# Edge counts of a graph kernel: one-hot rows of two edge columns made by one 16-bit compare

### What is the reference?

```python
B, N, D = (16, 2048, 128)
N_EDGES = 524288
M = Bc * Nc
dst = jnp.concatenate([edge_index[1], loops])
e_max = jax.ops.segment_max(e, dst, num_segments=M)
ee = jnp.exp(e - e_max[dst])
denom = jax.ops.segment_sum(ee, dst, num_segments=M)
agg = jax.ops.segment_sum(msg, dst, num_segments=M)
```

### Which lines change?

The one-hot tiles get a last dimension of two, so that element z belongs to column 2b + z. The destinations' parts become bf16 instead of f32 (the values are at most 255), the numbers compared with them are stored twice side by side, and each pair of columns is made by two `tensor_tensor` compares (256 and 512 elements) instead of four `tensor_scalar` ones (twice 128 and 256). TensorE reads stationary and moving operand at a step of two elements. The rings hold 9 pairs instead of 20 columns in the first stage and 20 pairs instead of 40 columns in the second. A pair is made in the portion that holds its first column, and both engines wait once for a pair instead of once for a column.

```diff
--- before.py
+++ after.py
@@ -156,14 +156,15 @@
 
 
     def __init__(self, nc, sb, sem, dst, counts, psum, columns, portions, tag,
-                 ring=20):
+                 ring=9):
         self.nc, self.dst, self.counts, self.psum, self.C, self.portions = nc, dst, counts, psum, columns, portions
-        self.RING = ring
+        self.RING, self.BLK = ring, 2
+        assert columns % self.BLK == 0
         self.raw = sb(f"{tag}_raw", [P, 2, columns], I32)
-        self.part = sb(f"{tag}_part", [P, 2, columns], F32)
+        self.part = sb(f"{tag}_part", [P, 2, columns], BF16)
         self.iotai = sb(f"{tag}_iotai", [P, NHI], I32)
-        self.iota = sb(f"{tag}_iota", [P, NHI], BF16)
-        self.hot = sb(f"{tag}_hot", [P, self.RING, P + NHI], BF16)
+        self.iota = sb(f"{tag}_iota", [P, NHI, self.BLK], BF16)
+        self.hot = sb(f"{tag}_hot", [P, self.RING, P + NHI, self.BLK], BF16)
         self.made = sem(f"{tag}_made")
         self.loaded = sem(f"{tag}_loaded")
         self.split = sem(f"{tag}_split")
@@ -178,7 +179,8 @@
 
     def first(self, dve):
         dve.wait_ge(self.made, 1)
-        self.nc.vector.tensor_copy(self.iota[:], self.iotai[:]).then_inc(self.made, 1)
+        self.nc.vector.tensor_copy(self.iota[:], self.iotai[:].unsqueeze(2).broadcast_to([P, NHI, self.BLK])
+                                   ).then_inc(self.made, 1)
         dve.wait_ge(self.made, 2)
 
     def load(self, sp, i):
@@ -198,17 +200,24 @@
     def make(self, dve, i, k):
 
         for c in self.cols(k):
-            if c >= self.RING:
-                dve.wait_ge(self.counted, self.C * i + (c - self.RING + 1))
-            h = self.hot[:, c % self.RING]
-            self.nc.vector.tensor_scalar(h[:, 0:P], self.iota[:, 0:P], self.part[:, 0, c:c + 1], None, ALU.is_equal)
-            self.nc.vector.tensor_scalar(h[:, P:], self.iota[:], self.part[:, 1, c:c + 1], None,
+            if c % self.BLK:
+                continue
+            blk = c // self.BLK
+            if blk >= self.RING:
+                dve.wait_ge(self.counted, self.C * i + self.BLK * (blk - self.RING + 1))
+            h = self.hot[:, blk % self.RING]
+            low, high = (self.part[:, d, c:c + self.BLK].unsqueeze(1) for d in range(2))
+            self.nc.vector.tensor_tensor(h[:, 0:P], self.iota[:, 0:P], low.broadcast_to([P, P, self.BLK]),
+                                         ALU.is_equal)
+            self.nc.vector.tensor_tensor(h[:, P:], self.iota[:], high.broadcast_to([P, NHI, self.BLK]),
                                          ALU.is_equal).then_inc(self.hot_ready, 1)
 
     def count(self, pe, i, k):
         for c in self.cols(k):
-            pe.wait_ge(self.hot_ready, self.C * i + (c + 1))
-            h = self.hot[:, c % self.RING]
+            blk, z = divmod(c, self.BLK)
+            if z == 0:
+                pe.wait_ge(self.hot_ready, self.C // self.BLK * i + (blk + 1))
+            h = self.hot[:, blk % self.RING, :, z]
             self.nc.tensor.matmul(self.psum, h[:, 0:P], h[:, P:], start=(c == 0),
                                   stop=(c == self.C - 1)).then_inc(self.counted, 1)
 
@@ -689,7 +698,7 @@
         dst, counts = edges
         turns = E0 // 2
         hist = EdgeCount(nc, sb, sem, dst[:, B * COUNT0:], counts, bank[7][:, 0:NHI], COUNT1 // turns, TURN, "cntb",
-                         ring=40)
+                         ring=20)
 
         zeroed = sem("v_zeroed")
         cleared = sem("v_cleared")
```

### What did one profiled run look like?

How to read it: one execution, slowest core, us unless ns; L and a number is a source line. 1 busy time by engine, 2 the same in 40 slices (tenths; PEclk the granted TensorE clock), 3 DMA queues, 4 the chain that set the end, 5 groups by cost and what they waited for, 6 DMA issues and landing times. The chain is left out here.

```text
span 11709.7 us, 84534 instructions
## 1 busy us (share of the span) xinstructions
PE 5363.1 (46%) x20795; PEld 3127.3 (27%) x20795; DVE 4831.0 (41%) x13362; ACT 2011.8 (17%) x3739; POOL 5292.8 (45%) x5293
## 2 busy tenths in 40 slices
PE   0112999999978996888512112121212122121135
PEld 0111666666656772333200000000000000000012
DVE  9996666666657873434211111111111111111168
ACT  0000333333322321111011111111111111111100
POOL 0000111111110004333477777777777777777662
PEclk9755999999989998888756555565556565565568
DMA  0002000000002112332411111111111111111165
GB/s 14 0 0 101 23 23 23 22 21 21 20 19 89 57 52 51 56 58 59 51 34 36 33 36 35 35 39 31 39 32 39 33 36 34 36 39 31 39 168 190
DMA packets 382082, 514.68 MB, mean 44 GB/s; under 512 B 215894, under 2 KB 302735, under 8 KB 357139
## 3 DMA queue, kind: packets, MB, share of 16 engines
q1 hardware_dynamic: 184466, 260.41, 7.9%
q0 software_dynamic: 164992, 77.85, 6.8%
q10 hardware_dynamic: 32256, 171.98, 3.7%
HBM read 249.78 MB, written 263.86 MB: 44 GB/s over the span
## 5 line engine op out<-in xcount | busy, mean ns | idle before, releaser
L1501 POOL DMA_INDIRECT e_row<-rows_dram,e_idx x4096 | 4031.5, 984 | 1264.4 <-issue 1264.4
L1447 PE MATMUL e_bank<-e_hid,e_w 128*128 128x512 f32 x1024 | 592.9, 714 | 4189.1 <-ACT e_hid L1477 4189.1
L1534 DVE COPY e_idx<-e_allidx 128x64 int32 x64 | 13.2, 206 | 4353.4 <-DMA e_row<-rows_dram,e_idx 4353.4
L1447 PEld LDWEIGHTS e_bank<-e_hid,e_w 128*128 128x128 f32 x1024 | 220.7, 223 | 4492.4 <-issue 4492.4
L388 POOL COPY a_xc<-a_xp 128x1573 f32<-128x1573 f32 x104 | 167.7, 1617 | 1224.2 <-PE a_bank L441 1111.7
L205 DVE TENSOR_SCALAR a_cnta_hot<-a_cnta_iota,a_cnta_part 128x256 bf16<-128x256 bf16 x2368 | 693.1, 293 | 0.0
L1485 ACT ACTIVATE e_ex<-e_dx 128x512 f32<-128x512 f32 x64 | 40.3, 630 | 3573.7 <-DVEq L1547 3573.7
L204 DVE TENSOR_SCALAR a_cnta_hot<-a_cnta_iota,a_cnta_part 128x128 bf16<-128x128 bf16 x2368 | 649.6, 274 | 0.0
L397 POOL DMA_INDIRECT xb_dram<-a_so,a_sidx x256 | 251.4, 982 | 813.5 <-DVE a_sidx L664 548.1
L467 PE MATMUL a_bank<-a_taps,a_xt 121*128 121x100 f32 x2704 | 590.9, 360 | 2.0 <-ACT a_xt L531 2.0
L951 POOL DMA_INDIRECT v_dram<-c_td,c_fidx x256 | 251.4, 982 | 736.4 <-DVE c_td L1076 660.8
(11 more groups left out here) (345 smaller groups left out, 10655.0 us busy)
## 6 DMA issues: line engine op xcount, KB each, us to landing
e_row<-rows_dram,e_idx POOLq DMA_INDIRECT x4096
ys_dram<-e_y ACTq DMA_DIRECT2D x64, 1024.0 KB, 4.0
f_ye<-ys_dram SPq DMA_DIRECT2D x64, 1024.0 KB, 4.8
res_dram<-e_st ACTq DMA_DIRECT2D x64, 768.0 KB, 3.3
xb_dram<-a_taps SPq DMA_DIRECT2D x4, 5120.0 KB, 31.1
b_tok<-xb_dram SPq DMA_DIRECT2D x80, 256.0 KB, 2.7
yb_dram<-b_y ACTq DMA_DIRECT2D x80, 256.0 KB, 2.0
x_dram<-a_xs SPq DMA_DIRECT2D x9, 2048.0 KB, 6.3
```

The costliest lines, as they stand in the source:

```text
L1447: mm = nc.tensor.matmul(bank[UPB + n % DNB][:], w2[:, n % NE, f], hid[:, n % 2, f], start=(f == 0), stop=(f == NF1 - 1))
L1501: nc.gpsimd.indirect_dma_start(row[:, s, u], None, rows, bass.IndirectOffsetOnAxis(ap=idx[:, s, u:u + 1], axis=0)).then_inc(gath[s], 16)
```

### What were the times without the change?

| stretch (us from the start) | TensorE busy | VectorE busy | ScalarE busy | GpSimd busy | granted clock |
|---|---|---|---|---|---|
| whole, 11709.7 us | 5363.1 | 4831.0 | 2011.8 | 5292.8 | 0.735 |
| 1219 to 3394, first stage, 2175 us | 1972.38 | 1390.42 | 764.27 | 384.71 | 0.93 |
| 1219 to 1338, one image's patch phase, 119 us | 116.95 | 118.70 | 63.12 | 17.90 | 1.00 |
| 3538 to 4375, experts with counts, 837 us | 796.10 | 680.10 | 267.30 | 0.00 | 0.97 |

### What did the forecast say?

VectorE and TensorE together were taken to pace the first stage's patch phases, TensorE the expert stage. Of 79 us of waits about 50 go, at most 3 in the expert stage: 11703 - 50 is about 11653 us, range 11600 to 11712.

### Faster or slower?

Run time stayed within half a per cent, down by 0.49%.

The changed kernel takes 11648.9 us (median of five runs, 11627.89 to 11659.22) beside 11703.05 us for the kernel before (median of five, 11690.81 to 11719.42). The ratio is 0.9951, 95% interval 0.9936 to 0.9965: faster by half a per cent.

A forecast was written before the change was run, and what follows sets the result against it.

The forecast's parts named there:

- That TensorE and VectorE both fill the phase: First stage, each of 8 images' patch phase: VectorE busy 118.7 of 119 us, TensorE 117, so both pace it.
- That the gain can be read from TensorE's waits: First stage: a faster compare helps only by TensorE's 79.0 us of waits on VectorE; about 50 go, the rest moves.
- The rate of 16-bit compares, two elements per 1.04 ns: VectorE's compares: 16-bit tensor_tensor taken at twice the f32 rate, so 0.27 + 0.53 us halves to 0.40 for two columns.
- The fixed cost of an instruction: VectorE's compares: about 0.13 us fixed in each instruction, 0.26 for two, giving 0.66 us or less for two columns.
- the 5 of the prediction: First stage, VectorE: compares at 0.66 us for two columns save about 5 us in an image's 107 us.
- That the step of two elements costs TensorE nothing: TensorE's 4096 matmuls stay at 0.11 us with operands at a step of two; half speed would add about 440 us.
- up to 3 had been expected as gain: Expert stage: TensorE paces the work and waits 3.2 us for the rows, so at most 3 us are gained.
- The way to the other side: Broadcast operands hold compares at one element a cycle: 1.06 us for two columns, about 12250 us; chance of slower 0.18.

### Why was the prediction right, and which of its steps were off?

The prediction was that two columns would cost VectorE 0.66 us instead of 0.72, that TensorE would lose about 50 of its 79 us of waits for the compares, and that the kernel would go from 11703 to 11653 us. It took 11648.9 us, 0.9951 of the time before (0.9936 to 0.9965). Direction and place of the gain were foreseen; that the number came so close is in part luck, as told below.

**The main cause of the outcome** is the cheaper compare in the eight patch phases of the first stage. VectorE needed 0.72 us for two columns and was busy for 121.25 of the first phase's 121.35 us. With 0.54 us it is no longer last, TensorE runs without a gap (113.24 of 113.49 us), and the first stage is 55.6 us shorter, more than the 52.2 us by which the whole span shrank. Three variants bear this out. With the pairs' waits and increments but the old compares the kernel took 11701 us, 1.0019 of the time of the kernel before that ran beside it. With the same number of instructions but one f32 operand, 0.94 us for two columns, it took 12126 us, 1.0378. With 0.66 us for two columns, the 128-wide rows made as before, it took 11641 us, 0.996, as good as the change within the intervals.

**That TensorE and VectorE both fill the phase: right.** It bounds the gain. VectorE's time for the compares fell by 25% and the phase by 6.5%, for TensorE's own 113 us lie just below. The variant with 0.66 us shows the edge: VectorE busy 113.09 us beside TensorE's 114.55 in a stretch of 114.80, and no wait for compares. So 0.66 us for two columns was enough here, and the rest of the saving, down to 0.54, is spare time on VectorE.

**That the gain can be read from TensorE's waits: wrong, and here lies the luck.** The prediction held that a faster compare helps only by the waits TensorE has for it, took 50 of the 79 us without saying from what, and let the rest turn into waits for other engines. No such waits appeared. And waits are no measure of the loss: with only the waits and increments made for pairs, TensorE waited 129 us in place of 81 (the 79 before its weight loads and 2 before its matmuls), and the patch phase took 121.4 us as before, because VectorE, which never paused, set its length. What the change brings in a phase is the distance between the two engines, 121.35 less 113.49 us, and 62.6 us over the eight phases. Some 7 us of these went again in the stretches between the phases, where no counts run, and 3.4 us in the rest of the trace, which leaves the 52.2. That this is near 50 was not worked out ahead.

**The rate of 16-bit compares, two elements per 1.04 ns: right.** 256 more elements add 0.13 to 0.14 us between starts (0.20 to 0.34), and 0.26 with one f32 operand (0.34 to 0.60). The Trainium skill, "VectorE: DVE Perf Modes", section "The perf-mode tier table", has bf16 tensor_tensor at twice the f32 rate, and this trace agrees, for operands broadcast in the middle dimension with two elements innermost.

**The fixed cost of an instruction: mis-sized.** The prediction took over 0.13 us from tensor_scalar. The tensor_tensor compare has about 0.07 us (0.20 us between starts less 256 elements at 0.52 ns, an estimate), so two columns cost 0.54 and not 0.66 us. This had no effect on the time, as 0.66 was enough. A slip stands beside it: 0.06 us less for each of an image's 148 pairs is 9 us, not the 5 of the prediction; its sum did not use the 5.

**That the step of two elements costs TensorE nothing: missed.** Bursts of 22 matmuls take 2.66 us in place of 2.57, 5 ns for each, and with only the moving operand at a step of two they still take 2.66. Over the 2368 matmuls of the first stage that is some 12 us, an estimate, by which the gain could have been larger. In the expert stage it would be 9 us. The trace shows 2.0 us lost there, where up to 3 had been expected as gain, but that stage's length says little: it was 836.1 us before, 838.1 after, and 840.5 with the old matmuls and only the waits and increments changed.

**The way to the other side**, a compare at one element per 1.04 ns, was priced at 12250 us. The variant with an f32 operand is that case: 12126 us. Errors partly cancel in the estimate. Two columns cost 0.94 and not 1.06 us, and the expert stage lost 75 and not 150 us. But GpSimd's copies were held up and TensorE's granted clock fell to 0.84 in the patch phase, which the estimate had not thought of.

### What carries over to other kernels?

Before making an engine's work cheaper, read how far below it the next engine lies in that same stretch: here 8 of 121 us, so a quarter off VectorE's compares gave 6.5% of the phase and no more. The other engine's waits do not tell this: they rose from 81 to 129 us in a variant whose phases took as long as before. A broadcast tensor_tensor with two 16-bit elements innermost ran at 0.52 ns an element here, and two columns share the fixed cost of an instruction; whether it needs the two innermost elements was not tried. TensorE can read the interleaved result at a step of two elements for 5 ns a matmul, but at a step of four a matmul of 256 columns took 0.23 us in place of 0.114. A chain of tensor_tensor instructions that never pauses should be checked for what GpSimd does beside it.

### What did the runs show of the hardware beyond what was expected?

**TensorE's moving operand at a step of four bf16 elements, 8 bytes, was read at half speed**: 0.23 us for 256 columns in a burst, beside 0.114 at a step of two and 0.109 at a step of one. With blocks of four columns, and so this step, the kernel took 12092.78 us. The weights were at the same step in that kernel, and their loads took 0.117 us in place of 0.097; but the first count of a burst started 0.11 us after the matmul ahead of it, and a matmul with ordinary weights started 0.23 us after a count, so it is the moving operand that takes the time. The Trainium skill, "SBUF — State Buffer", section "Door 1: The DMA port swizzle", says that a 16-byte line needs at least two hits for full bandwidth, four fp32 elements to a line. Four hits, as at a step of two, agree with it nearly; two hits, as at a step of four, ran at half the rate here, and the measurement decides.

**Unbroken tensor_tensor compares with one f32 operand kept GpSimd's copy out until they ended.** A copy of 1.57 us took 12.9 to 16.7 us in the first patch phase, and each of these long copies ended 1.4 us after VectorE had stopped because its ring was full. With both operands of 16 bits the copies took 1.55 to 1.72 us, and it was VectorE's instruction beside them that was held, 1.8 us in place of 0.42. The Trainium skill, "SBUF — State Buffer", section "Who interferes with whom", says that a VectorE instruction with two SBUF inputs contends with a GpSimd instruction that reads SBUF, and, in its point on VectorE's two-port modes, that whichever issues first gets the shared ports for its whole instruction while the other is blocked. Both traces agree with the contention. That GpSimd should lose to some 13 us and more of separate instructions in a row in one case and win at once in the other is what these runs add. Why the two differ was not tried.
